# Token dispatch of a mixture-of-experts block: three small routing tables instead of two, the expert loop entered on the first of them

**Trace summary.** How to read it: one execution, slowest core, us unless ns; L and a number is a source line. 1 busy time by engine, 2 the same in 40 slices (tenths; PEclk the granted TensorE clock), 3 DMA queues, 4 the chain that set the end, 5 groups by cost and what they waited for, 6 DMA issues and landing times.

```text
span 187.8 us, 4606 instructions
## 1 busy us (share of the span) xinstructions
PE 159.3 (85%) x1113; PEld 129.1 (69%) x1114; DVE 106.2 (57%) x533; ACT 94.2 (50%) x250; POOL 89.7 (48%) x118
## 2 busy tenths in 40 slices
PE   0998959999366587889999999999999999978970
PEld 0445519774255486789999999999997576653860
DVE  0134689757866964248565666656564556620482
ACT  2264287342462200345657777777855354450283
POOL 5049520574578888875546454554644234260000
PEclk9999995555555555579999999999999999999996
DMA  5689999992021212322563755646421110004823
GB/s 147 201 318 234 352 433 419 412 411 97 21 75 68 71 66 77 106 91 81 161 177 87 197 159 168 173 97 189 153 68 47 46 41 15 11 5 117 331 83 140
DMA packets 16722, 28.84 MB, mean 154 GB/s; under 512 B 2704, under 2 KB 11288, under 8 KB 15552
## 3 DMA queue, kind: packets, MB, share of 16 engines
q1 hardware_dynamic: 13600, 23.15, 38.7%
q0 software_dynamic: 2816, 5.25, 8.0%
q10 hardware_dynamic: 288, 0.23, 0.4%
HBM read 21.26 MB, written 7.88 MB: 155 GB/s over the span
## 4 chain that ended last, share of the span: by engine, by line
PE 66%; DVE 9%; DMA 8%; issue 6%; POOL 6%; ACT 2%; SPq 1%; DVEq 0%; POOLq 0%; ACTq 0%
PE bank L1291 19%; PE bank L1249 16%; PE bank L1266 4%; PE bank L1146 4%; PE bank L1237 3%; DMA con<-consts 3%; POOL leaky L582 3%; POOL h_beta L589 3%; PE bank L1216 3%; DMA w_sb<-y_rows 2%; PE bank L1279 2%; PE bank L1113 2%; DMA ht_sb<-h_t 2%; PE bank L1122 2%; PE bank L1209 2%
## 5 line engine op out<-in xcount | busy, mean ns | idle before, releaser
L616 POOL DMA_INDIRECT y_rows<-yo,dst x40 | 39.3, 982 | 45.7 <-issue 17.7
L1291 PE MATMUL bank<-w_sb,hid 128*128 (+1 forms) x320 | 42.5, 276 | 1.6 <-ACT hid L503 1.3
L1291 PEld LDWEIGHTS bank<-w_sb,hid 128*128 128x128 f32 (+1 forms) x320 | 38.0, 181 | 2.9 <-issue 2.2
L605 POOL DMA_INDIRECT x_rows<-x_rows,slot x32 | 31.7, 992 | 16.6 <-issue 7.7
L1249 PE MATMUL bank<-xt,w_now 128*128 128x128 f32 x256 | 35.8, 284 | 0.6 <-issue 0.5
L1249 PEld LDWEIGHTS bank<-xt,w_now 128*128 128x128 f32 x256 | 32.2, 198 | 1.6 <-issue 1.2
L489 ACT ACTIVATE hid<-bank,by_q 128x128 f32<-128x128 f32 x64 | 20.0, 363 | 20.2 <-PE bank L1249 18.9
L912 DVE TENSOR_SCALAR hid<-bank,by_q 128x128 f32<-128x128 f32 x64 | 20.5, 347 | 3.6 <-PE bank L1249 3.0
L931 DVE TENSOR_TENSOR yo<-bank,b_sb 128x128 f32<-128x128 f32 x32 | 9.3, 292 | 20.2 <-PE bank L1291 14.0
L484 ACT ACTIVATE w_now<-w_sb 128x512 f32 x32 | 20.0, 626 | 0.7 <-issue 0.4
L897 DVE COPY xt<-bank 128x128 f32<-128x128 f32 x40 | 11.4, 285 | 5.9 <-PE bank L1237 5.0
(11 more groups left out here) (199 smaller groups left out, 280.8 us busy)
## 6 DMA issues: line engine op xcount, KB each, us to landing
w_sb<-w SPq DMA_DIRECT2D x8, 1024.0 KB
xg<-x_rows SPq DMA_DIRECT2D x32, 65.0 KB
x_rows<-pad_rows SPq DMA_DIRECT2D x1, 1040.0 KB, 8.2
ht_sb<-h_t SPq DMA_DIRECT2D x4, 256.0 KB, 4.0
h_sb<-h SPq DMA_DIRECT2D x4, 256.0 KB, 5.5
b_sb<-b SPq DMA_DIRECT2D x1, 1024.0 KB
z_sb<-w SPq DMA_DIRECT2D x2, 512.0 KB
v_sb<-w SPq DMA_DIRECT2D x2, 512.0 KB
```

The costliest lines, as they stand in the source:

```text
L605: nc.gpsimd.indirect_dma_start(x_rows[:, :], bass.IndirectOffsetOnAxis(ap=slot[:, k:k + 1], axis=0), x1_rows[:, t, :], None).then_inc(disp ...
L616: nc.gpsimd.indirect_dma_start(y_rows[:, :], bass.IndirectOffsetOnAxis(ap=dst[:, q:q + 1], axis=0), yo[:, q % DEPTH, :], None, bounds_chec ...
L1291: ins = nc.tensor.matmul(ps_y[k % 2][rows, 0:D], hid[:, k % 2, c, rows], w_sb[:, bass.ds(e * (2 * F) + F + c * P, P)], start=c == 0, stop= ...
```

**Timings so far.**

| | us |
|---|---|
| median of 3 executions | 190.3 (189.79 to 190.41) |
| profiled execution, its own time | 189.91 |
| profiled execution, span of the records | 187.8 |
| TensorE matmul busy | 159.3 (85%) |
| VectorE busy | 106.2 (57%) |
| ScalarE busy | 94.2 (50%) |
| GpSimd busy | 89.7 (48%) |
| mean granted TensorE clock | 0.846 |

**Computes.**

```python
def _L0_attn_ref(h, Wl, Wr, att_l, att_r, Wf, ln_gamma, ln_beta):      # h: 8 x 256 x 128, 8 heads of 16
    fl, fr = heads(h @ Wl.T), heads(h @ Wr.T)
    sl, sr = einsum('bhnd,d->bhn', leaky(fl), att_l[0]), einsum('bhnd,d->bhn', leaky(fr), att_r[0])
    p = softmax(sl[:, :, :, None] + sr[:, :, None, :], axis=-1)
    ctx = einsum('bhnm,bhmd->bhnd', p, fr)
    return layernorm(h + merge(ctx) @ Wf.T) * ln_gamma + ln_beta

def _L0_ffn_ref(tensor, Wr, br, W1, b1, W2, b2):                        # 16 experts, 2 selected, 128 -> 512 -> 128
    probs = softmax(einsum('bsd,de->bse', tensor, Wr) + br, axis=-1)
    topv, topi = top_k(probs, 2)
    gate = sum(one_hot(topi, 16) * topv[..., None], axis=-2)
    h = relu(einsum('bsd,edh->bseh', tensor, W1) + b1)
    y = einsum('bseh,ehm->bsem', h, W2) + b2
    return einsum('bse,bsem->bsm', gate, y)

x = layernorm(x + attn(x))
x = layernorm(x + ffn(x))
```

**Change tried.** The token tiles come in six chunks (2, 2, 4, 2, 2, 4), and there are three tables: after 10 token tiles expert tiles 0 to 3, after 12 the next four, after 16 the rest. The loop is entered after the second table. The third is made inside it: its offsets, rows and tables are steps 1 to 4 on VectorE and steps 1, 3 and 4 on TensorE; the softmax of the gates follows in steps 5 to 7. Tiles 0 to 3 are fetched after 20 dispatching DMAs, tiles 4 to 7 after 24, later ones after all 32, as before. Both runs of `idle` are gone. There are eight result buffers, which lie in the dead `row` and `rrow`, and the hardware loop has eight tiles in a round where it had four. The order of the front's work on TensorE, VectorE, ScalarE and GpSimd is new as well.

```diff
-CHUNKS = ((0, 2), (2, 2), (4, 4), (8, 4), (12, 4))
+CHUNKS = ((0, 2), (2, 2), (4, 4), (8, 2), (10, 2), (12, 4))
-EARLY = NCH - 2
+NR = 3
+EARLY = NCH - NR
+Q0 = 4
+DEEP = 2 * DEPTH
-IDLE = (6, 4)
-TABLE_COLS = ((0, QE), (QE, QC))
+TABLE_COLS = ((0, Q0), (Q0, QE), (QE, QC))
-        yo = sb("yo", [P, DEPTH, D])
+        yo = [t[:, s, D * k:D * (k + 1)] for t in (row, rrow) for s in range(NHALF) for k in range(N // D)]
-        ps_chunk = (bk[5], bk[6], bk[0], bk[1], bk[3])
+        ps_chunk = (bk[5], bk[6], bk[0], bk[1], bk[2], bk[3])
-        ps_table, ps_byq = (bk[4], bk[5]), (bk[2], bk[6])
+        ps_table, ps_byq = (bk[4], bk[4], bk[5]), (bk[6], bk[6], bk[6])
@@ loop
+            def whole(q):
+                step(q, q % DEPTH, q // DEPTH, q % DEEP, q // DEEP)
             for q in range(QE):
-                step(q, q % DEPTH, q // DEPTH)
-            with engine.Fori(QE // DEPTH, FULL // DEPTH - 1) as i:
-                for k in range(DEPTH):
-                    step(DEPTH * i + k, k, i)
-            for q in range(FULL - DEPTH, Q):
-                step(q, q % DEPTH, q // DEPTH)
+                whole(q)
+            with engine.Fori(QE // DEEP, FULL // DEEP - 1) as r:
+                for u in range(DEEP):
+                    step(DEEP * r + u, u % DEPTH, r * (DEEP // DEPTH) + u // DEPTH, u, r)
+            for q in range(FULL - DEEP, Q):
+                whole(q)
@@ sync
             sp.wait_ge(tiles_ready, 1)
             first_at = [address(q) for q in range(DEPTH)]
-            sp.wait_ge(dispatched[0], 16 * K2 * CHUNKS[NCH - 1][0])
+            sp.wait_ge(dispatched[0], 16 * K2 * CHUNKS[EARLY + 1][0])
             for q, at in enumerate(first_at):
                 sp.dma_start(xg[:, q, :], x_rows[bass.ds(at, P), 0:W]).then_inc(x_in[q], 16)
+            sp.wait_ge(tiles_ready, 2)
+            sp.wait_ge(dispatched[1], 16 * K2 * CHUNKS[EARLY + 1][1])
             for q in range(DEPTH, QE):
                 fetch(q, q % DEPTH)
-            sp.wait_ge(tiles_ready, 2)
-            sp.wait_ge(dispatched[1], 16 * K2 * CHUNKS[NCH - 1][1])
+            sp.wait_ge(tiles_ready, 3)
+            sp.wait_ge(dispatched[2], 16 * K2 * CHUNKS[EARLY + 2][1])
@@ vector, the end of the front
-            count(0); logits(4); offsets(0); scaling2(4); rows(0); rank(4); count(1); tables(0); offsets(1); rows(1)
-            tables(1)
+            scaling1(5); moments2(4); rank(3); count(0); affine(5); scaling2(4); logits(4); moments2(5); rank(4)
+            offsets(0); rows(0); count(1); logits(5); tables(0); scaling2(5); offsets(1); rows(1); rank(5); count(2)
             tables(1)
@@ vector, the loop
+                if known(q) and q == 1:
+                    last_offsets()
                 if known(q) and q == 2:
+                    last_hot()
+                if known(q) and q == 3:
+                    rows(NR - 1)
+                if known(q) and q == 4:
+                    tables(NR - 1)
+                if known(q) and q == 5:
+                    scores()
+                if known(q) and q == 7:
                     gates()
-                if not known(q) or q >= DEPTH:
-                    dve.wait_ge(scattered[k], 16 * i)
+                if not known(q) or q >= DEEP:
+                    dve.wait_ge(scattered[u], 16 * r)
@@ tensor
-            rank(0); turn(2); apart(1); logits(1); carry_h(3); cross(1); rank(1); mix(3); logits(2); carry_h(4)
-            mix(4); rank(2); turn(3); logits(3); rank(3); turn(4); logits(4); offsets(0); rank(4); tables(0)
-            rows(0); offsets(1); idle(IDLE[0]); tables(1); rows(1)
+            rank(0); scores_l(1); apart(1); logits(1); turn(2); cross(1); rank(1); carry_h(4); mix(3); logits(2)
+            mix(4); carry_h(5); rank(2); mix(5); turn(3); logits(3); turn(4); rank(3); logits(4); offsets(0)
+            turn(5); rank(4); logits(5); rows(0); tables(0); offsets(1); rank(5); tables(1); rows(1)
             pe.wait_ge(w_in, 16 * (E // 2 + 1))
             pe.wait_ge(by_q_ready, 2)
-            idle(IDLE[1])
             turn_x(0, 0, 0)
             up(0, 0)
             turn_x(1, 1, 0)
+                if known(q) and q == 1:
+                    offsets(NR - 1)
+                if known(q) and q == 3:
+                    tables(NR - 1)
+                if known(q) and q == 4:
+                    rows(NR - 1)
```

More of the change, by code:

```diff
@@ L88, in shape_constants @@
     put("half_floor", P * e + P + S + REGION * p)
-    at = np.where(q < QE, q, later + half // 2)
+    at = np.where(q < QE, q - Q0 * (q >= Q0), later + half // 2)
     put("tile", at)
@@ L166, in routed_block @@
         pad_rows = sb("pad_rows", [P, W])
[L167 to L173, removed]
+        cnt = sb("cnt", [E, NR])
+        ntl = sb("ntl", [E, NR + 1])
+        rest = sb("rest", [E, NR + 1])
+        done = sb("done", [E, NR - 1])
+        taken = sb("taken", [E, 1])
+        offs = sb("offs", [E, NR, 4])
+        lead = sb("lead", [E, NR])
+        base_row = sb("base_row", [E, NR])
         twice = sb("twice", [E, 1])
@@ L255, in routed_block @@
         spaced = sem("spaced")
-        dispatched = [sem(f"dispatched{r}") for r in range(2)]
+        dispatched = [sem(f"dispatched{r}") for r in range(NR)]
         ntl_ready, off_ready, hot_ready, hot_row_ready, rows_summed, by_q_summed, tiles_ready, by_q_ready, offs_read = (
@@ L264, in routed_block @@
         x_in = [sem(f"x_in{k}") for k in range(DEPTH)]
-        scattered = [sem(f"scattered{k}") for k in range(DEPTH)]
+        scattered = [sem(f"scattered{u}") for u in range(DEEP)]
         xt_done, xt_copied, dst_ready, first_link, row_no_link = (
@@ L374, in _ @@
                                  x_rows[bass.ds(at[u], S), 0:W]).then_inc(x_in[q % DEPTH], 16)
-            for k in range(DEPTH):
-                sp.wait_ge(scattered[k], 16 * len(range(k, Q, DEPTH)))
+            for u in range(DEEP):
+                sp.wait_ge(scattered[u], 16 * len(range(u, Q, DEEP)))
             for g, (t0, n) in enumerate(GROUPS):
@@ L507, in _, with step @@
             load_w1(0, 0)
-            def step(q, k, i):
+            def step(q, k, i, u, r):
                 if known(q) and q == 0:
                     act.wait_ge(by_q_ready, 1)
+                if known(q) and q == Q0 - 1:
+                    act.wait_ge(by_q_ready, 2)
+                if known(q) and q == Q0 + 2:
+                    act.wait_ge(exin_ready, 1)
+                    nc.scalar.activation(exo[:, :, :], exin[:, :, :], ACT.Exp).then_inc(exo_ready, 1)
                 if known(q) and q == QE - 1:
-                    act.wait_ge(by_q_ready, 2)
+                    act.wait_ge(by_q_ready, 3)
                     act.wait_ge(gates_ready, 1)
@@ L599, in dispatch @@
                     pool.wait_ge(pads_out, 16)
+                r = max(0, c - EARLY)
                 for t in range(t0, t0 + n):
@@ L606, in dispatch @@
                                                      bass.IndirectOffsetOnAxis(ap=slot[:, k:k + 1], axis=0),
-                                                     x1_rows[:, t, :], None).then_inc(dispatched[c // (NCH - 1)], 16)
-            subtract(0); subtract(1); add_beta(0); add_beta(1); add_beta(2); add_beta(3); subtract(2); subtract(3)
-            dispatch(0); dispatch(1); dispatch(2); dispatch(3); dispatch(4)
+                                                     x1_rows[:, t, :], None).then_inc(dispatched[r], 16)
+            add_beta(0); subtract(0); add_beta(1); subtract(1); add_beta(2); add_beta(3); subtract(2); subtract(3)
+            dispatch(0); dispatch(1); dispatch(2); dispatch(3); dispatch(4); dispatch(5)
             for q in range(Q):
@@ new lines, in offsets @@
+                link(nc.vector.tensor_copy(offs[:, r, 0:2], ps_table[r][0:E, 0:2]))
+                link(nc.vector.tensor_scalar(from_q[:, lo:hi], iota, offs[:, r, 0:1], None, ALU.is_ge))
+                nc.vector.scalar_tensor_tensor(hot[:, lo:hi], iota, offs[:, r, 1:2], from_q[:, lo:hi], ALU.is_lt,
+                                               ALU.mult, accum_out=(done[:, 0:1], taken[:, :])[r]
+                                               ).then_inc(hot_ready, 1)
+                if r:
+                    dve.wait_ge(hot_ready, r + 1)
+                    nc.vector.tensor_tensor(done[:, r:r + 1], done[:, r - 1:r], taken[:, :], ALU.add)
+                    link(nc.vector.tensor_tensor(lead[:, r:r + 1], offs[:, r, 0:1], done[:, r - 1:r], ALU.subtract))
@@ new lines, in offsets, with last_offsets @@
+                link(nc.vector.scalar_tensor_tensor(base_row[:, r:r + 1], (lead[:, r:r + 1] if r else offs[:, r, 0:1]),
+                                                    -float(P), views["first_row"][0:E, :], ALU.mult, ALU.add))
+            def last_offsets():
+                r = NR - 1
+                lo, hi = TABLE_COLS[r]
+                dve.wait_ge(off_ready, r + 1)
+                iota = views["tile"][0:E, lo:hi]
```

(77 more changed lines are left out.)

99 lines of the change are left out of this document (38 added, 61 removed).

**Predicted.** TensorE was taken to set the end, its loop running without gaps once entered. Entry -5.7, clock +1, table +1.5 and delays +0.8 gave -2.4, with a little for the front about -3: 187.3 us, range 184.4 to 190.9.

**Outcome.** Run time went up by 3.3%.

The changed kernel took 196.8 us (median of 10 executions, 194.4 to 200.7) against 190.1 us (188.3 to 191.8) for the kernel before on the same chips: a ratio of 1.033, 95% interval 1.026 to 1.039. It is slower by 6.7 us, and the prediction of 187.3 us was wrong in sign and outside its range. The profiled execution took 195.4 us and spans 193.6 us, against 187.8 before; its mean granted clock is higher, 0.871 against 0.846. Some executions of any of these kernels run at a lower clock throughout; ratios leave them out, so they need not be the quotient of the medians, and the profiles of two experiments (the wait for the gates moved, the softmax alone ahead) fell in such executions, so only short stretches are read from them.

The account below looks back on a forecast made before the run.

Parts of the forecast that it names:

- the first up product would start 5.5 to 6 us earlier, with its rows there in time: Loop entry: first up product at about 72.5 instead of 78.30 us; rows ready, the 20th dispatch having ended at 66.2.
- an earlier entry gives its time to the end: TensorE's loop: it runs without gaps once entered, so the earlier entry counts in full, -5.7 us in the sum.
- the clock would warm up at a cost of 1 us: Loop's start: real work warms the clock instead of idle transposes, up products take 2.08 against 0.89 us, losing about 1 us.
- The strongest way to the other side that was named: Loop: VectorE's table work leaves TensorE gaps, half clock three tiles more, each about 2.4 us longer, 193 us; slower overall 0.19.
- the third table costs TensorE 1.5 us and other engines' delays 0.8 us: Third table inside the loop: TensorE some 1.5 us, VectorE delayed in four steps, about 1 us together, summed as 0.8.
- tiles from the eighth on would get their rows just in time: Loop's later tiles: they need the last dispatch, which ended at 84.06, and want it near 88 us, just enough.

**Why the prediction was wrong.**

The main cause: the earlier entry into the loop brought nothing, and the work that was moved into the loop's first eight steps to allow it cost time there. TensorE entered 8.35 us earlier and had lost all of it by tile 4, while GpSimd's last dispatching DMAs ran; then the softmax of the gates, now in steps 5 to 7, held the up product of tile 8 and cost another 4.3 us. With the third table and the softmax back ahead of the loop, the entry back at 78.37 with them, and the rest of the change kept, the kernel took 189.6 us, 1.006 times the kernel before (1.001 to 1.012), where the whole change is at 1.033 (1.026 to 1.039). With only the softmax ahead the ratio is 1.016 (1.005 to 1.027), with only the table ahead, and the entry at 74.80, it is 1.019 (1.012 to 1.026): each brings back about half, as far as these intervals tell.

**That the first up product would start 5.5 to 6 us earlier, with its rows there in time: too small, and the rows weren't there.** It starts at 69.95 instead of 78.30, 8.35 us earlier. The rows of the first tile are what held it:

```profile
69.02 0.45 PE L1279 MATMUL bank<-par,xg 128*128 128x128 f32 x1 [2.69 <-DMA xg<-x_rows]
```

TensorE was idle for 2.69 us until the fetch, issued at 66.99, had ended at 68.88. The prediction took the end of the 20th dispatching DMA's record, 66.2, for the time at which its rows can be fetched. In the changed kernel that record starts at 64.49 and ends at 65.47, but its landing is recorded at 66.65, and the fetch took 1.89 us more. So the last 2.69 us ahead of the entry were set by the dispatches and the fetch behind them, and not by the second table.

**That an earlier entry gives its time to the end: this step failed first.** It took the whole 5.7 us into its sum, on the ground that TensorE runs without gaps once the loop is entered. Taking a tile by the moment at which VectorE begins to add the bias to its result, 7.6 of the 8.35 us are left at tile 0, 0.8 at tile 3 and none at tile 4. From 76.3 to 86.7 us most of TensorE's semaphore updates come 1.4 to 3.7 us behind the recorded ends of their matmuls, while GpSimd's dispatching DMAs run beside it, one each 1.47 us, and the engines that wait for the updates stand still. Two runs show that this doesn't need the table: without the third table the updates were up to 6.5 us late, until 3.4 us behind the start of the last dispatch; and in the kernel before, with twelve small memsets holding GpSimd so that its last dispatch started 2.2 us later, updates became up to 2.7 us late, tile 3 came 2.65 us later and the whole took 194.3 us, 1.017 times (1.0131 to 1.0205). Tile 3 comes 6.6 to 8.1 us behind the start of the last dispatch in the kernel before (6.9), in the changed one (7.0) and in six variants, whether the first up product starts at 70 or at 78 us. In the three other variants it was more: 10.6 us without memsets between the dispatches, and 9.4 and 9.7 us in the two whose profiled executions ran at a lower clock (ScalarE's wait for the gates moved, the softmax alone ahead). In the kernel before, where next to no update is late, the entry alone can account for the time of tile 3; in the changed one it can't. The last dispatch moved only from 83.09 to 82.19, so if it is what sets tile 3, there was about 1 us to win here. The prediction looked at the dispatches only for rows: those of the first tiles, and those of tile 8.

**That the clock would warm up at a cost of 1 us: the cost was near, the picture wasn't.** The clock rose at 75.3, 5.4 us after the entry, where it rose 3.7 us after it before. At 2.07 us for an up product at half clock and 0.89 at full, these 1.65 us more are an estimated 0.9 us. It then fell to 0.50 at 85.6, behind stretches of 2 us in which TensorE was busy for 0.37 (78 to 80) and 0.82 us (82 to 84), and again at 99.2, behind 3 us with 0.81 us of work (96 to 99). The Trainium skill, "TensorE: Matmul & The Clock Gate", section "HAM oscillation — how this bites in real kernels", tells that waits between bursts of matmuls send the engine back to half rate, so that the next burst starts cold. This trace agrees: TensorE's two falls to 0.50 stand behind such gaps. What it costs is another matter: with transposes of nothing put into TensorE's gaps the clock was full throughout the loop, tile 31 came 0.3 us earlier, and the kernel took 196.7 us. The strongest way to the other side that was named, VectorE's table work leaving gaps and so half clock for three tiles more, was nearest to what happened, but its 193 us came from the clock alone: the gaps were there, and most of their cost was the waiting itself.

**That the third table costs TensorE 1.5 us and other engines' delays 0.8 us: the term was too small by what was left out of it.** The prediction priced the table and not the softmax that follows it in steps 5 to 7: that term stands at nothing in its sum. There ScalarE waits 3.6 us for VectorE's `g` ahead of its copy of the weights for tile 8:

```profile
ACT w_now L490 <- DVE g L924: 3.6, 1, 3.6
PE bank L1291 <- ACT w_now L490: 1.9, 1, 1.9
```

These are waits of the changed kernel, 66 to 112 us (total, times, longest). TensorE stands for 1.9 us behind that copy, then the clock falls for 3.4 us. From tile 6 to tile 9 the kernel before takes 5.7 us and the changed one 10.0, a loss of 4.3 us. With the softmax ahead of the loop this stretch takes 6.0 us, with the table ahead and the softmax in place 10.1 us: it is the softmax. With the clock kept up it takes 8.5 us, so about 1.5 of the 4.3 us are the clock and 2.8 the wait. With ScalarE's wait for the gates moved behind its weight copies it takes 6.8 us, though the whole still took 195.0 us, 1.025 times (1.016 to 1.033). The table's own price isn't shown. Moving it into the loop brought the entry forward from 74.80 to 69.95, and still the ratio rose by 1.4 points (1.033 against 1.019), some 2.7 us of 190: the table and the earlier entry together lost time, where the prediction had the entry more than pay for the table. The table's bias, row and expert products alone stand for 1.97 us on the chain (1.05, 0.68 and 0.24), against the 1.5 us that were put down for TensorE.

**That tiles from the eighth on would get their rows just in time: right.** No wait for rows stands on the chain between tiles 7 and 9; it was the gates and not the rows that held tile 8. What its fetch, issued at 90.87, had waited for was the third table and not the last dispatch.

In sum, from the trace: +8.35 us at the entry, -8.38 by tile 4 (dispatching DMAs beside the loop and the table's work, whose shares the runs don't tell apart exactly), -0.5 up to tile 6, -4.3 from tile 6 to 9, -0.2 up to tile 31, -0.75 behind it. Open are two things: the last 0.75 us, in the half tiles and the reading back of the results, which together vary from 42.3 to 44.4 us between kernels; and in what way a dispatching DMA holds back TensorE's updates, and why it doesn't at the entry. The memset between two dispatches isn't it: without memsets updates were still up to 2.4 us late.

**What to carry to other kernels.**

Before entering a loop earlier, ask what else still runs beside its first rounds, and find what its first rounds wait for: here the first waited for a DMA to land, TensorE's updates then came late until shortly behind the last dispatch, and 8.35 us of earlier entry were worth nothing. Small work put into a dense loop is to be priced by the engine that waits for it in program order and not by its busy time: a softmax with 1.4 us of VectorE work cost 4.3 us, since ScalarE's next weight copy stood behind its wait. A half-clock stretch may be the mark of a wait; take the wait away before paying for fillers.

**What the runs showed of the hardware.**

Indirect DMAs issued by GpSimd one each 1.47 us beside TensorE's loop go with late semaphore updates of TensorE: 1.4 to 3.7 us behind the recorded end in the changed kernel, up to 6.5 us without the third table, up to 2.7 us in the kernel before with its dispatches moved. They need something more than these DMAs: at half clock at the start of the loop, with the DMAs at the same pace, five updates of the changed kernel (72.0 to 74.9 us) and four of the kernel before (79.5 to 81.6 us) stand within 0.1 us. Whether that is the full clock, which came at 75.3 and 82.0 us, or the denser work behind it isn't told apart. In the steady loop GpSimd issues an indirect DMA each 1.9 us at full clock, and no update is more than 0.3 us late. The late updates come about 1.47 us apart (85.06, 86.52 and 87.97 us in the kernel without the third table), and there the last two came at half clock.

The rows that an indirect DMA writes are reported as landed well behind the end of its record on GpSimd: for the 20th dispatch of the changed kernel the record ends at 65.47 and the landing is at 66.65 us.

In the views the late updates show as waits that end by "remote" or "another core or an unknown queue" in a kernel on one core: there the recorded end of the matmul had come long before.
